# LSTM layer outputs kept by column residue instead of in row order

## The chip, the cores and the metric

The kernel runs on one core of one Trainium2 chip. The metric is device time in microseconds of one execution; each kernel is timed several times, and the median counts. TensorE (PE in the rows, PEld its weight loads), VectorE (DVE), ScalarE (ACT), GpSimd (POOL) and SyncE (SP) run their own instruction lists in order and meet only at semaphores.

## The reference

The input is 16 batches of 512 rows of 128 features. Four graph layers follow one another, each on the relu of a layer norm and with a residual. The change lies in the fourth: two graph convolutions, and then four small LSTMs whose windows get longer. LSTM `p` takes the rows of `h` in windows of `p`, runs over each window, and puts its last hidden state in the place of the window's last row; LSTM `p+1` reads the result.

```python
h = relu(einsum('ts,bsh->bth', adj, x @ Wg0 + bg0))
h = relu(einsum('ts,bsh->bth', adj, h @ Wg1 + bg1))
for p in range(1, MAX_SKIP + 1):            # 1, 2, 3, 4
    nw = Tv // p                            # Tv = 512
    wins = h[:, :nw * p, :].reshape(Bv * nw, p, Hd)
    last = _lstm_last(Wih[p - 1], Whh[p - 1], bih[p - 1], bhh[p - 1], wins)
    idx = jnp.arange(nw) * p + (p - 1)
    h = h.at[:, idx, :].set(last.reshape(Bv, nw, Hd))
# one step of _lstm_last; gates i, f, g, o
g = x_t @ Wih.T + h @ Whh.T + bias
c = sigmoid(f) * c + sigmoid(i) * tanh(g)
h = sigmoid(o) * tanh(c)
```

## The kernel before, in words

The first three layers are untouched by the change. The fourth is `phase_c`. Features lie on the 128 partitions, and the 512 rows of a batch are columns. Every matrix that TensorE reads is kept as two parts, `hi` and `lo` (`Split`), and a product is three matmuls: hi by hi, hi by lo, lo by hi (`split_matmul`, lines 42 to 44).

The work goes in four turns (`GROUPS`). A turn has two streams, 0 and 1, of two batches each (`PAIR`), with a set of four PSUM banks each, `bank_a` and `bank_b`, one bank for each gate. Within a turn the convolutions come first, and then 11 LSTM units (`UNITS`), always stream 0 and then stream 1 (`ORDER`): two units for p=1 (one batch each), then steps 0 to p-1 for p=2, 3 and 4, with both batches side by side. A unit is thus one step of one LSTM: 512 columns for p=1 and 2, 340 for p=3, 256 for p=4. Step 0 has three gates (no forget gate, the state being zero), the others four.

What a unit does, and where:

- TensorE (`lstm_step`): products with the inputs. `windows` picks the columns `t, t+p, t+2p, ...` of each batch out of `s.h`, so the matmul reads every p-th column. At steps after the first these products come ahead (lines 42 to 44), and the hidden state of the step before follows (`lstm_product`, lines 1621 to 1629), read from `s.step`, which is contiguous.
- ScalarE (lines 1535 and 1538): one activation for each gate out of PSUM, then the tanh of the cell.
- GpSimd (line 1571): input gate times candidate, at steps after the first.
- VectorE (`lstm_cell`, `lstm_h`): cell times forget gate and the sum (1724, 1727), or the one product at step 0 (1721); after the tanh `hi`, the full hidden state in place, and `lo` (1740, 1742, 1744). At the last step of a window `hi` and `lo` go back into `s.h`, to every p-th column.

Besides, VectorE normalises the next turn's input after unit 2 (line 182) and splits it after unit 4 (line 1695). After the last unit `whole_h` (line 1748) adds `hi` and `lo` of all 1024 columns, and TensorE transposes the sum (`out_rows_of`). If a turn follows, its first convolution (`conv_input`) stands ahead of those transposes in TensorE's list. Every engine's order is written out by hand. The storage of `s.agg` is free between the second convolution and the next turn's input, and `s.f`, the split input of the next turn, is the same storage.

## Time and profile before

| What | us |
|---|---|
| Median of three runs (lowest, highest) | 1276.42 (1275.62, 1278.59) |
| Profiled execution, span | 1274.9 |
| Busy: TensorE, VectorE, ScalarE, GpSimd | 1141.7, 896.8, 574.6, 148.1 |
| One turn of `phase_c`, 893.50 to 1025.00 | 131.50 |
| In it the LSTM units from p=2 on, 915.34 to 1000.45 | 85.11 |

The profiler follows one execution; its span runs from the first to the last instruction, and no other time is given for that execution. Times in the rows count from the span's start. A matmul's end is modelled, so neighbouring matmuls overlap on paper: what one costs in a row of matmuls is the distance between two starts. An idle time in brackets names what ended it.

### The profile page before, as it was taken

The page shows a single profiled execution, that of the slowest core. Times are in us where ns is not written, and L with a number is a line of the kernel's source. Part 1 is how long each engine was busy: PE and PEld are TensorE (multiplying, and loading weights), DVE is VectorE, ACT ScalarE, POOL GpSimd, SP SyncE. Part 2 cuts the span into 40 slices and gives each one's busy share as a digit, 9 for nine tenths or more (in the row PEclk, how much of TensorE's full clock was granted, in tenths as well). Part 3 has the DMA queues.
Part 4 walks back from the last instruction along what each step waited for, and adds up shares of the span by engine and source line. Part 5 has one row for each costly group of instructions (what it writes and reads, how often), then busy time and mean ns, then how long its engine had stood idle before and what let it go on. Part 6 is the DMA issues. An engine that isn't in the chain of part 4 may idle for free. (4 is left out here: it accounts for less than half of the span.)

```text
span 1274.9 us, 17309 instructions
## 1 busy us (share of the span) xinstructions
PE 1141.7 (90%) x5405; PEld 917.2 (72%) x5405; DVE 896.8 (70%) x2156; ACT 574.6 (45%) x1109; POOL 148.1 (12%) x154
## 2 busy tenths in 40 slices
PE   6899999999999999859955698999899989998997
PEld 5777777777777778747843585688568866886686
DVE  6736767677777767698879867657775677566556
ACT  2324353635353534343556535443544454435443
POOL 0001020101102010100024010110111110110011
PEclk9999999999999999888989898999999989999898
DMA  6000000000000000000000300001000100000001
GB/s 174 9 1 1 1 0 0 0 0 0 0 0 0 0 1 0 1 1 1 0 1 1 67 1 1 1 1 34 0 0 0 33 0 0 0 16 17 1 1 34
DMA packets 27543, 12.56 MB, mean 10 GB/s; under 512 B 7152, under 2 KB 26480, under 8 KB 27504
## 3 DMA queue, kind: packets, MB, share of 16 engines
q1 hardware_dynamic: 27504, 12.09, 3.7%
q8 instruction: 19, 0.31, 0.1%
q14 instruction: 20, 0.16, 0.0%
HBM read 7.89 MB, written 4.19 MB: 9 GB/s over the span
## 5 line engine op out<-in xcount | busy, mean ns | idle before, releaser
L1535 ACT ACTIVATE s_gates<-bank_b,gate_bias 128x512 f32<-128x512 f32 (+2 forms) x156 | 75.8, 564 | 55.1 <-PE bank_b L1627 54.8
L1535 ACT ACTIVATE s_gates<-bank_a,gate_bias 128x512 f32<-128x512 f32 (+2 forms) x156 | 75.7, 564 | 53.7 <-PE bank_a L1627 53.6
L165 POOL TENSOR_TENSOR ln_rstd<-ln_var,pow_half 128x8 f32<-128x8 f32 (+1 forms) x24 | 39.4, 1641 | 504.9 <-DVE ln_var L159 504.9
L1724 DVE TENSOR_TENSOR s_c<-s_c,s_gates 128x256 f32<-128x256 f32 (+2 forms) x48 | 42.4, 884 | 77.0 <-ACT s_gates L1535 77.0
L868 DVE TENSOR_TENSOR Y<-bank_a,Y 128x512 f32<-128x512 f32 x48 | 33.0, 688 | 87.9 <-PE bank_a L44 87.9
L1571 POOL TENSOR_TENSOR s_gates<-s_gates 128x256 f32<-128x256 f32 (+2 forms) x48 | 44.9, 935 | 396.4 <-ACT s_gates L1535 396.4
L1740 DVE TENSOR_TENSOR s_h_hi<-s_tc,s_gates 128x512 fp32r<-128x512 f32 (+2 forms) x88 | 50.5, 574 | 51.0 <-ACT s_tc L1538 51.0
L1538 ACT ACTIVATE s_tc<-s_c 128x512 f32<-128x512 f32 (+2 forms) x88 | 45.2, 514 | 86.2 <-DVE s_c L1727 52.0
L741 ACT ACTIVATE Y<-Y,neg_max 128x512 f32<-128x512 f32 x64 | 46.1, 721 | 79.0 <-DVE neg_max L909 76.9
L173 ACT ACTIVATE Y<-X,ln_shift,ln_rstd 128x128 f32 (+1 forms) x128 | 51.0, 482 | 34.9 <-POOL ln_shift L167 34.9
L572 PE MATMUL bank_b<-ident,Y 128*128 128x128 f32 x320 | 46.8, 283 | 15.4 <-DVE Y L929 8.3
L572 PE MATMUL bank_a<-ident,Y 128*128 128x128 f32 x384 | 54.1, 277 | 5.6 <-ACT Y L173 2.5
L42 PE MATMUL bank_a<-x_t_hi,R_hi 128*128 128x512 f32 x144 | 57.1, 397 | 0.0
L44 PE MATMUL bank_a<-x_t_hi,R_lo 128*128 128x512 f32 x144 | 57.0, 396 | 0.0
L43 PE MATMUL bank_a<-x_t_lo,R_hi 128*128 128x512 f32 x144 | 56.9, 395 | 0.0
L44 PE MATMUL bank_b<-s_h_hi,wih_t_lo 128*128 128x256 f32 (+2 forms) x120 | 55.1, 459 | 0.0
L43 PE MATMUL bank_b<-s_h_lo,wih_t_hi 128*128 128x256 f32 (+2 forms) x120 | 55.1, 459 | 0.0
L44 PE MATMUL bank_a<-s_h_hi,wih_t_lo 128*128 128x256 f32 (+2 forms) x120 | 55.0, 458 | 0.0
L43 PE MATMUL bank_a<-s_h_lo,wih_t_hi 128*128 128x256 f32 (+2 forms) x120 | 54.9, 458 | 0.0
L42 PE MATMUL bank_b<-s_h_hi,wih_t_hi 128*128 128x256 f32 (+2 forms) x120 | 54.8, 457 | 0.0
L42 PE MATMUL bank_a<-s_h_hi,wih_t_hi 128*128 128x256 f32 (+2 forms) x120 | 54.6, 455 | 0.0
L572 PEld LDWEIGHTS bank_b<-ident,Y 128*128 128x128 f32 x320 | 38.2, 145 | 21.7 <-DVE Y L929 11.9
(378 smaller groups left out, 3362.7 us busy)
## 6 DMA issues: line engine op xcount, KB each, us to landing
X<-in_x_dram SPq DMA_DIRECT2D x16, 256.0 KB, 4.7
out_dram<-X SPq DMA_DIRECT2D x16, 256.0 KB, 2.6
adj_rows<-in_adj_dram SPq DMA_DIRECT2D x1, 1024.0 KB, 5.9
lstm_raw<-in_L_gnn_Whh_dram SPq DMA_DIRECT2D x1, 768.0 KB, 7.9
w_raw<-in_L_gnn_W_dram SPq DMA_DIRECT2D x2, 128.0 KB, 2.2
wg_raw<-in_L_gnn_Wg_dram SPq DMA_DIRECT2D x2, 64.0 KB, 5.3
bg_raw<-in_L_gnn_bg_dram SPq DMA_DIRECT2D x2, 64.0 KB, 3.6
w_raw<-in_L_gnn_w_dram SPq DMA_DIRECT2D x1, 64.0 KB, 5.2
```

Of the source, the lines that this page charges most:

```text
L42: pe.matmul(out, w.hi, x.hi, start=start, stop=False, skip_group_check=shared)
L43: pe.matmul(out, w.hi, x.lo, start=False, stop=False, skip_group_check=shared)
L44: return pe.matmul(out, w.lo, x.hi, start=False, stop=stop, skip_group_check=shared)
L165: pool.tensor_tensor(rstd, self.var[:, :], pow_half[:, :], ALU.pow).then_inc(self.has_rstd, 1)
L173: last = act.activation(self.rows[:, k, b, :], self.tile(X, pair, k, b), ACT.Identity, bias=self.of_tile(self.shift, n, t), scale=self.of_ ...
L572: last = pe.transpose(bank[:, k * P:(k + 1) * P], tile, ident[:, :])
L741: act.activation(probs[:, nt, :], scores[:, nt, :], ACT.Exp, bias=neg_max[:, b, nt:nt + 1], scale=-1.0, accum_out=row_sum[:, b, nt:nt + 1] ...
L1535: act.activation(s.gates[:, g, 0:width], s.banks[g][:, 0:width], ACT.Tanh if g == CELL else ACT.Sigmoid, bias=gate_bias[:, p - 1, g:g + 1] ...
L1538: act.activation(s.tc[:, 0:width], s.c[:, 0:width], ACT.Tanh).then_inc(s.has_tc, 1)
L1571: pool.tensor_tensor(s.gates[:, CELL, 0:width], s.gates[:, INPUT, 0:width], s.gates[:, CELL, 0:width], ALU.mult).then_inc(s.added, 1)
L1724: dve.tensor_tensor(c, c, s.gates[:, FORGET, 0:width], ALU.mult).then_inc(s.kept, 1)
L1740: dve.tensor_tensor(hi, tc_w, o_w, ALU.mult).then_inc(s.h_hi, 1)
```

## The change

The hidden layer is no longer kept in row order once LSTM 1 is through. Instead:

- The output of p=1 goes to the storage of `s.agg` by halves: first the even rows of both batches, then the odd ones (`halves`). The two steps of p=2 then read 512 contiguous columns each.
- For p=3 and p=4 the layer is kept in twelve groups by the row's residue modulo 12 (`by_twelfth`). A group has 43 columns for each of the two batches, 86 in all, padded. Step t of p=3 reads the groups t, t+3, t+6, t+9, so four runs of 86 columns (344 instead of 340); p=4 reads three runs (258 instead of 256). Their last steps write such runs.
- p=2 ends with odd rows: VectorE writes them straight into the odd groups, and reads the tanh and the output gate with a step of six columns (`sixths`). The even rows, which p=2 leaves as they were, are copied from `s.agg` into the even groups by GpSimd (`evens`): two copies for each stream and turn, after the `lo` of unit 1.
- TensorE waits for the copies ahead of p=3, and ScalarE ahead of the next turn's split input, which overwrites `s.agg`.
- `whole_h` is two operations, one for each batch, that read the groups and write row order with a step of 12 columns.
- Four memsets ahead of the phase clear the two columns that `sixths` reads beyond the end.

The core of the diff (where `columns(...)[0] * columns(...)[1]` stood, `width_of(...)` stands now):

```diff
+    TWELFTHS = 12
+    RUN = -(-N // TWELFTHS)
+    SLOTS = PAIR * RUN
+    TAIL = 2
+    EVENS_AT = 1
...
-                self.rows = sb(ctx, n + "rows", [P, PAIR, KT, D])
-                self.h = sb_split(ctx, n + "h", [P, PAIR, N])
+                self.rows_of_all = sb(ctx, n + "rows", [P, TWELFTHS * SLOTS])
...
+                self.by_twelfth = sb_split(ctx, n + "h", [P, TWELFTHS * SLOTS])
+                self.h = self.by_twelfth[:, 0:PAIR * N].view("p (b n) -> p b n", b=PAIR)
                 self.agg = sb_split(ctx, n + "agg", [P, PAIR, N])
+                self.by_half = self.agg.view("p b n -> p (b n)")
...
-        def windows(part, unit):
-            _, _, bs, ts = columns(unit)
-            return part[:, bs, ts]
...
+        def width_of(unit):
+            return {1: N, 2: N, 3: TWELFTHS // 3 * SLOTS, 4: TWELFTHS // 4 * SLOTS}[unit[0]]
+
+        def inputs(s, part, unit):
+            p, t, b0, _ = unit
+            if p == 1:
+                return part(s.h)[:, b0, :]
+            if p == 2:
+                return part(s.by_half)[:, t * N:(t + 1) * N]
+            return part(s.by_twelfth).rearrange("p (f m) -> p f m", f=TWELFTHS)[:, t::p, :]
...
+        def halves(part, b):
+            return part.rearrange("p (e b j) -> p e b j", e=2, b=PAIR)[:, :, b, :]
+
+        def twelfths(part, odd):
+            of = part.rearrange("p (w o m) -> p w o m", o=2, m=SLOTS)[:, :, odd, :]
+            return of.rearrange("p w (b a) -> p w b a", b=PAIR)
+
+        def sixths(ap, offset):
+            return bass.AP(ap.tensor, ap.offset + offset, [ap.ap[0], [1, TWELFTHS // 2], [N // 2, PAIR], [TWELFTHS // 2, RUN]])
...
                     act.wait_ge(s.ln.has_rows, u + 1)
+                    wait_some(act, s.evens, 2 * u)
...
+                def evens(s, u):
+                    pool.wait_ge(s.h_lo, UN * u + EVENS_AT + 1)
+                    apart(pool, passed)
+                    pool.tensor_copy(twelfths(s.by_twelfth.hi, 0), sixths(as_f32(s.by_half.hi), 0)).then_inc(s.evens, 1)
+                    pool.tensor_copy(twelfths(s.by_twelfth.lo, 0), sixths(as_f32(s.by_half.lo), 0)).then_inc(s.evens, 1)
...
                     for s, n in ORDER:
+                        if n == EVENS_AT:
+                            evens(s, u)
                         if n in later:
                             lstm_product(s, u, n)
...
-                    x = Split(windows(s.h.hi, unit), windows(s.h.lo, unit))
+                    x = Split(inputs(s, lambda parts: parts.hi, unit), inputs(s, lambda parts: parts.lo, unit))
...
+                    if p == 3 and t == 0:
+                        pe.wait_ge(s.evens, 2 * u + 2)
...
-                    if t == p - 1:
-                        tc_w, o_w = by_batch(s.tc, unit), by_batch(s.gates[:, OUTPUT, :], unit)
-                        hi, lo = windows(s.h.hi, unit), windows(s.h.lo, unit)
+                    if t < p - 1:
+                        tc_w, o_w, hi, lo = tc, o, s.step.hi[:, 0:width], s.step.lo[:, 0:width]
+                    elif p == 1:
+                        tc_w, o_w = (ap.rearrange("p (j e) -> p e j", e=2) for ap in (tc, o))
+                        hi, lo = halves(s.by_half.hi, unit[2]), halves(s.by_half.lo, unit[2])
+                    elif p == 2:
+                        tc_w, o_w = sixths(s.tc, 0), sixths(s.gates_padded, OUTPUT * N)
+                        hi, lo = twelfths(s.by_twelfth.hi, 1), twelfths(s.by_twelfth.lo, 1)
                     else:
-                        tc_w, o_w, hi, lo = tc, o, s.step.hi[:, 0:width], s.step.lo[:, 0:width]
+                        tc_w, o_w = like_inputs(tc, unit), like_inputs(o, unit)
+                        hi = inputs(s, lambda parts: parts.hi, unit)
+                        lo = inputs(s, lambda parts: parts.lo, unit)
...
-                    dve.tensor_tensor(s.h_full, as_f32(s.h.hi[:, :, :]).rearrange("p b n -> p (b n)"),
-                                      as_f32(s.h.lo[:, :, :]).rearrange("p b n -> p (b n)"), ALU.add).then_inc(s.has_h_full, 1)
+                    for b in range(PAIR):
+                        of_b = lambda part: part.rearrange("p (f b a) -> p f b a", f=TWELFTHS, b=PAIR)[:, :, b, :]
+                        last = dve.tensor_tensor(s.h_full[:, b * TWELFTHS * RUN:(b + 1) * TWELFTHS * RUN].rearrange("p (a f) -> p f a", f=TWELFTHS),
+                                                 of_b(as_f32(s.by_twelfth.hi)), of_b(as_f32(s.by_twelfth.lo)), ALU.add)
+                    last.then_inc(s.has_h_full, 1)
```

How the change moves instructions stands below at two places. A row is line, operation, output and inputs by name, and shape. GpSimd, in the loop over turns, from the layer norm's last scale to the first products (of unit 3, p=2 step 1), before:

```order
L167 TENSOR_TENSOR s1_ln3_shift<-s1_ln3_neg_mean,s1_ln3_rstd 128x8
L1570 ISA
L1571 TENSOR_TENSOR s0_gates<-s0_gates 128x512
L1571 TENSOR_TENSOR s1_gates<-s1_gates 128x512
L1570 REGISTER_ALU
L1571 TENSOR_TENSOR s0_gates<-s0_gates 128x340
```

The same place of the changed kernel:

```order
L167 TENSOR_TENSOR s1_ln3_shift<-s1_ln3_neg_mean,s1_ln3_rstd 128x8
L1591 ISA
L1593 CAST s0_h_hi<-s0_agg_hi 128x6x86
L1594 CAST s0_h_lo<-s0_agg_lo 128x6x86
L1593 CAST s1_h_hi<-s1_agg_hi 128x6x86
L1594 CAST s1_h_lo<-s1_agg_lo 128x6x86
L1599 ISA
L1600 TENSOR_TENSOR s0_gates<-s0_gates 128x512
L1600 TENSOR_TENSOR s1_gates<-s1_gates 128x512
```

Four copies of 516 columns now stand ahead of the first product in GpSimd's list. VectorE, at the last unit of stream 0 (p=4, step 3), where the sum over the whole layer stands between the two streams, before:

```order
L1740 TENSOR_TENSOR s0_h_hi<-s0_tc,s0_gates 128x256
L1742 TENSOR_TENSOR s0_tc<-s0_tc,s0_gates 128x256
L1744 TENSOR_TENSOR s0_h_lo<-s0_tc,s0_h_hi 128x256
L1747 REGISTER_ALU
L1748 TENSOR_TENSOR s0_rows<-s0_h_hi,s0_h_lo 128x1024
L1724 TENSOR_TENSOR s1_c<-s1_c,s1_gates 128x256
```

And of the changed kernel:

```order
L1780 TENSOR_TENSOR s0_h_hi<-s0_tc,s0_gates 128x3x86
L1782 TENSOR_TENSOR s0_tc<-s0_tc,s0_gates 128x258
L1784 TENSOR_TENSOR s0_h_lo<-s0_tc,s0_h_hi 128x3x86
L1787 REGISTER_ALU
L1790 TENSOR_TENSOR s0_rows<-s0_h_hi,s0_h_lo 128x12x43 x2
L1757 TENSOR_TENSOR s1_c<-s1_c,s1_gates 128x258
```

The last step writes three runs of 86 columns, and the one sum of 1024 columns has become two of 516, in the same place of the list.

## Rows read from the trace of the kernel before

**Rows 1.** Head of the page: the whole profiled execution.
```profile
span 1274.9 us, 17309 instructions
```

**Rows 2.** Windows, one stretch: length, busy us (instructions) of PE, PEld, DVE, ACT, POOL; clock; DMA.
```profile
915.34:1000.45 85.11, 82.04 (x342) 63.70 (x343) 55.72 (x103) 40.87 (x85) 9.92 (x11) 0.94 0.00 0
```

**Rows 3.** Timeline of PE, p=2: start, us, engine, line, op, operands, count.
```profile
928.60 0.63 PE L44 MATMUL bank_a<-s_h_hi,wih_t_lo 128*128 128x512 f32 x1
929.06 0.41 PE L1623 MATMUL bank_a<-s_h_hi,whh_t_hi 128*128 128x512 f32 x1
929.30 0.39 PE L1624 MATMUL bank_a<-s_h_hi,whh_t_lo 128*128 128x512 f32 x1
929.53 0.39 PE L1623 MATMUL bank_a<-s_h_hi,whh_t_hi 128*128 128x512 f32 x1
```

**Rows 4.** Timeline of PE, p=3.
```profile
947.33 0.48 PE L42 MATMUL bank_a<-s_h_hi,wih_t_hi 128*128 128x340 f32 x1
...
950.64 0.48 PE L44 MATMUL bank_a<-s_h_hi,wih_t_lo 128*128 128x340 f32 x1
950.94 0.34 PE L1623 MATMUL bank_a<-s_h_hi,whh_t_hi 128*128 128x340 f32 x1
951.12 0.32 PE L1624 MATMUL bank_a<-s_h_hi,whh_t_lo 128*128 128x340 f32 x1
951.27 0.32 PE L1623 MATMUL bank_a<-s_h_hi,whh_t_hi 128*128 128x340 f32 x1
```

**Rows 5.** Timeline of PE, p=4.
```profile
977.77 0.41 PE L44 MATMUL bank_a<-s_h_hi,wih_t_lo 128*128 128x256 f32 x1
978.00 0.30 PE L1623 MATMUL bank_a<-s_h_hi,whh_t_hi 128*128 128x256 f32 x1
...
978.25 0.28 PE L1623 MATMUL bank_a<-s_h_hi,whh_t_hi 128*128 128x256 f32 x1
978.37 0.28 PE L1624 MATMUL bank_a<-s_h_hi,whh_t_lo 128*128 128x256 f32 x1
```

**Rows 6.** Windows of 4 us around the first matmuls of p=3.
```profile
946.00:950.00 4.00, 4.00 (x15) 3.79 (x14) 3.38 (x6) 2.74 (x5) 0.00 (x0) 0.57 0.00 0
950.00:954.00 4.00, 4.00 (x20) 3.32 (x19) 3.01 (x6) 3.19 (x6) 0.69 (x1) 1.00 0.00 0
```

**Rows 7.** Timeline of DVE, p=2 to p=4 of the same turn.
```profile
925.65 0.68 DVE L1721 TENSOR_TENSOR s_c<-s_gates 128x512 f32<-128x512 f32 x1
...
929.10 2.14 DVE L182 TENSOR_SCALAR s_rows<-X,s_ln_rstd,s_ln_shift 128x128 f32 x8
...
932.76 1.31 DVE L1724 TENSOR_TENSOR s_c<-s_c,s_gates 128x512 f32<-128x512 f32 x1 [1.52 <-ACT s_gates L1535]
...
936.95 0.69 DVE L1744 TENSOR_TENSOR s_h_lo<-s_tc,s_h_hi 128x512 fp32r<-128x512 f32 x1
...
952.11 1.22 DVE L1695 SCALAR_TENSOR_TENSOR s_agg_lo<-s_rows,s_agg_hi 128x1024 fp32r<-128x1024 f32 x1
...
959.29 0.89 DVE L1724 TENSOR_TENSOR s_c<-s_c,s_gates 128x340 f32<-128x340 f32 x1 [2.00 <-ACT s_gates L1535]
...
962.38 0.51 DVE L1744 TENSOR_TENSOR s_h_lo<-s_tc,s_h_hi 128x340 fp32r<-128x340 f32 x1
...
988.66 0.69 DVE L1724 TENSOR_TENSOR s_c<-s_c,s_gates 128x256 f32<-128x256 f32 x1 [1.14 <-ACT s_gates L1535]
...
991.21 0.42 DVE L1744 TENSOR_TENSOR s_h_lo<-s_tc,s_h_hi 128x256 fp32r<-128x256 f32 x1
...
998.72 0.62 DVE L1740 TENSOR_TENSOR s_h_hi<-s_tc,s_gates 128x256 fp32r<-128x256 f32 x1 [0.48 <-ACT s_tc L1538]
```

**Rows 8.** Timeline of POOL, first product of the turn.
```profile
932.22 1.30 POOL L1571 TENSOR_TENSOR s_gates<-s_gates 128x512 f32<-128x512 f32 x1 [33.24 <-ACT s_gates L1535]
```

**Rows 9.** Line 1748, the whole hidden state: count, ns min/median/max, forms.
```profile
L1748 DVE TENSOR_TENSOR s_rows<-s_h_hi,s_h_lo x8: 1224/1224/1226, 869.1 to 1267.4; 128x1024 f32<-128x1024 f32 x8
```

More of the change, by code:

```diff
@@ L1457, in __init__ @@
                 self.step = self.h1.view("p b k d -> p (b k d)")
-                self.gates = sb(ctx, n + "gates", [P, GATES, N])
+                self.gates_padded = sb(ctx, n + "gates", [P, GATES * N + TAIL])
+                self.gates = self.gates_padded[:, 0:GATES * N].rearrange("p (g n) -> p g n", g=GATES)
                 self.full = self.gates[:, 0:2, :]
                 self.c = sb(ctx, n + "c", [P, N])
-                self.tc = sb(ctx, n + "tc", [P, N])
-                self.h_full = self.rows[:, :, :, :].rearrange("p b k d -> p (b k d)")
+                self.tc = sb(ctx, n + "tc", [P, N + TAIL])
+                self.h_full = self.rows_of_all
                 self.ln = Norm(sb, ctx, sem, passed, n + "ln3", self.rows[:, :, :, :].rearrange("p b k d -> p k b d"), KT)
@@ L1486, in phase_c, with like_inputs @@
         streams = [Stream(s) for s in range(STREAMS)]
-        def columns(unit, q=None):
-            p, t, b0, b1 = unit
-            n = N // p
-            return n, b1 - b0, slice(b0, b1), slice(t, t + (n - 1) * p + 1, p)
-        def windows(part, unit):
-            _, _, bs, ts = columns(unit)
-            return part[:, bs, ts]
-        def by_batch(ap, unit):
-            n, nb, _, _ = columns(unit)
-            return ap[:, 0:nb * n].rearrange("p (b n) -> p b n", b=nb)
+        has_tail = sem("has_tail")
+        def width_of(unit):
[7 more added lines that the diff above has]
+            return part(s.by_twelfth).rearrange("p (f m) -> p f m", f=TWELFTHS)[:, t::p, :]
+        def like_inputs(ap, unit):
+            p = unit[0]
+            return ap if p < 3 else ap.rearrange("p (f m) -> p f m", m=SLOTS)
+        def halves(part, b):
[5 more added lines that the diff above has]
+            return bass.AP(ap.tensor, ap.offset + offset, [ap.ap[0], [1, TWELFTHS // 2], [N // 2, PAIR], [TWELFTHS // 2, RUN]])
         UN = len(UNITS)
@@ L1527, in lstm_step @@
                     p, t, _, _ = UNITS[n]
-                    width = columns(UNITS[n])[0] * columns(UNITS[n])[1]
+                    width = width_of(UNITS[n])
                     if n == 0:
@@ L1566, in _ @@
             def _(pool):
+                def evens(s, u):
[3 more added lines that the diff above has]
+                    pool.tensor_copy(twelfths(s.by_twelfth.lo, 0), sixths(as_f32(s.by_half.lo), 0)).then_inc(s.evens, 1)
                 def lstm_product(s, u, n):
-                    width = columns(UNITS[n])[0] * columns(UNITS[n])[1]
+                    width = width_of(UNITS[n])
                     pool.wait_ge(s.gates_read, READS * u + before[n] + 2)
@@ L1633, in lstm_step @@
                     p, t, b0, b1 = unit
-                    width = columns(unit)[0] * columns(unit)[1]
-                    x = Split(windows(s.h.hi, unit), windows(s.h.lo, unit))
+                    width = width_of(unit)
+                    x = Split(inputs(s, lambda parts: parts.hi, unit), inputs(s, lambda parts: parts.lo, unit))
                     w_x = lambda g: wih_t[:, p - 1, g * P:(g + 1) * P]
                     w_h = lambda g: whh_t[:, p - 2, g * P:(g + 1) * P]
-                    out_x = lambda g: by_batch(s.banks[g], unit)
+                    out_x = lambda g: like_inputs(s.banks[g][:, 0:width], unit)
                     out_h = lambda g: s.banks[g][:, 0:width]
@@ L1715, in lstm_cell @@
                 def lstm_cell(s, u, n):
-                    width = columns(UNITS[n])[0] * columns(UNITS[n])[1]
+                    width = width_of(UNITS[n])
                     t = UNITS[n][1]
@@ L1731, in lstm_h @@
                     p, t, _, _ = unit
[L1732 removed]
+                    width = width_of(unit)
                     tc, o = s.tc[:, 0:width], s.gates[:, OUTPUT, 0:width]
[L1734 to L1738 removed]
+                    if t < p - 1:
[6 more added lines that the diff above has]
+                        hi, lo = twelfths(s.by_twelfth.hi, 1), twelfths(s.by_twelfth.lo, 1)
+                    else:
+                        tc_w, o_w = like_inputs(tc, unit), like_inputs(o, unit)
+                        hi = inputs(s, lambda parts: parts.hi, unit)
+                        lo = inputs(s, lambda parts: parts.lo, unit)
                     dve.wait_ge(s.has_tc, UN * u + n + 1)
@@ L1786, in turn @@
                         x3(s, u)
+                for s in streams:
+                    dve.memset(s.tc[:, N:N + TAIL], 0.0)
+                    dve.memset(s.gates_padded[:, GATES * N:GATES * N + TAIL], 0.0).then_inc(has_tail, 1)
+                dve.wait_ge(has_tail, STREAMS)
                 for s in streams:
```

5 lines of the change are left out of this document (3 added, 2 removed).

## The prediction

> **What bounds the kernel now.** I read the page's head first: the profiled execution spans 1274.9 us [rows 1], 1.5 us under the 1276.42 us median of the three runs. I sum against that span and add 1.5 us at the end. Next I cut one turn (two streams, the second of the four) and in it the LSTM units from window length 2 on, which the change touches. In that stretch TensorE is busy 82.04 of 85.11 us and VectorE 55.72 [rows 2]: TensorE bounds it, with 3.1 us idle.
>
> Then the timeline, for the distance from one matmul's start to the next. The products with the inputs, which read every p-th column, come every 0.46 us for 512 columns; the products with the hidden state, as wide but contiguous, every 0.23 [rows 3]. For p=3 it is 0.30 against 0.15 [rows 4], for p=4 0.23 against 0.12 [rows 5]. So a step of 8 to 16 bytes doubles a matmul. It isn't the clock: a strided matmul of 340 columns lasts 0.48 us at 947.33 as at 950.64 [rows 4], while the granted clock is 0.57 and 1.00 in those windows [rows 6].
>
> **Removed: the strided reads.** A turn has 42 of them at p=2 (9 of each stream at step 0, 12 at each later step), 66 at p=3, 90 at p=4. They lose 0.23, 0.15 and 0.11 us: 9.7 + 9.9 + 9.9 = 29.5 us a turn, 118 in four. The four (two) columns of padding add under 0.01 us each. That is TensorE's saving, and not all of it can be had.
>
> **What is late next: VectorE's written order.** It takes cell, tanh wait, hi, tanh times output, lo of one stream's unit, then the other's, with nothing between. From the timeline [rows 7], start to end:
> - p=2, step 0: 929.10 - 925.65 = 3.45, and then the next turn's normalisation, 2.14: 5.6 us.
> - p=2, step 1: 932.76 to 936.95 + 0.69 = 4.88 us.
> - p=3, later steps: 959.29 to 962.38 + 0.51 = 3.60. Step 0 has one cell operation less (0.89 and a gap of 0.04) and the 1.22 us split of the next input: 3.9.
> - p=4, later steps: 988.66 to 991.21 + 0.42 = 2.97. Step 0, without the first 0.73: 2.2.
>
> TensorE's new time per unit is 9 or 24 contiguous matmuls: 2.1 and 5.5 at p=2, 1.4 and 3.7 at p=3, 1.1 and 2.9 at p=4. The larger of the two engines for the nine units: 5.6, 5.7 (step 1 of p=2, with the strided reads below), 3.9, twice 3.7, 2.2, three times 3.0: 33.8, for two streams 67.6 us instead of 85.1. **Gain 17.5 us a turn**, where TensorE alone would give 29.5.
>
> **Added on VectorE.** Length 1 now reads with a step of 8 bytes and writes contiguously. The lo of p=2 before reads and writes at 8 bytes in 0.69 us, as long as the contiguous cell operation's 0.68 [rows 7]: nothing. The last steps of p=3 and p=4 lose their strided writes, a little gain that stands nowhere in the maximum. Step 1 of p=2 now reads both operands at 24 bytes. The nearest row is the 16-byte one: 256 columns in 0.62 against 0.42 [rows 7], 0.78 ns a column, so 516 columns +0.40 us for hi and for lo: the 5.7 above. Lower end: nothing; upper: two strided operands cost twice, +0.80 each. The whole hidden state was one operation of 1.22 us [rows 9] and is now two of 516 columns written at 48 bytes: 2 x (0.69 + 0.40) = 2.18, +0.96. In three turns the next input's convolution on TensorE covers it; in the last turn nothing does, so 2 x 0.96 = 1.9 us. Ends: 0.1 and 3.5 us.
>
> The Trainium skill (Advanced Engine Details and Errata, SBUF Cachelines) has lines of 16 bytes and wants two hits in each for full speed. VectorE's rows agree (8 bytes free, 16 dear); TensorE's do not, which pays double at 8 bytes already [rows 3]. By the page p=2 would gain nothing and the sum be some 9 us later; the measured rows decide.
>
> **Added on GpSimd.** Four copies a turn of 516 columns, read at 24 bytes, before the first product of the turn (the order shown with the change). No copy is in the trace. The nearest row is the product of 512 columns, 1.30 us [rows 8]; a copy reads one operand instead of two, but strided, so I take 1.3. Ends: 0.7 (half) and 2.6 (double). They are off TensorE's path: what waits for them is p=3 at step 0, and behind them on GpSimd the product of p=2, step 1; both stand behind two units of 5.6 us on VectorE. What they cost comes through VectorE. The product runs from 932.22 to 933.52 [rows 8]; VectorE's operation, begun at 932.76, lasts 1.31 instead of 0.69 [rows 7]: it stands still until GpSimd ends. While the copies run VectorE has only such two-operand work. So 5.2 us a turn, less VectorE's own tanh waits in two units (3.45 - 4 x 0.69 = 0.7 each): **3.8 us a turn**. Ends: 0, if copies don't block, and 9.
>
> The Trainium skill (GPSIMD Engine Reference, Performance pitfalls for Q7 kernels) puts half as much again on reads whose step is over 8 bytes. No row here shows it; applied to the 1.30 us row it would make an estimated 1.95 a copy and the sum 16 x 0.65 = 10 us later.
>
> **Two smaller debits.** Of the 3.1 us of idle I keep 1.0: a new window length still waits for the last h of the one before. And after such a gap the clock is low for most of a 4 us window (0.57, [rows 6]), which hurt nothing while matmuls were strided, since these last the same; contiguous ones should double at the lower of the two levels, 1.2 of 2.4 GHz. A mean of 0.57 is 3.4 of 4 us at the lower level, where half, 1.7 us of work, is lost. VectorE covers part: I take 1.2 us a turn; ends 0 and 4.
>
> **The sum.** 17.5 - 3.8 - 1.0 - 1.2 = 11.5 us a turn, 46.0 in four. The last turn has no normalisation and no split on VectorE: 2 x 2.14 + 2 x 1.2 = 6.7 more. Less 1.9 for the whole hidden state and 0.3 for four memsets of two columns (between nothing and four times the 0.42 us of 256 columns, [rows 7]; they are nearest to nothing): 50.5. 1274.9 - 50.5 + 1.5 = **1226 us**.
>
> **The rivals.**
> - *The cover holds better.* Copies don't stop VectorE and its strided reads are free: 15 + 3 us more gain, **1208**. For it: a copy has one operand, and the rows show only two-operand work blocking. Against: the steps are wider than any row.
> - *Copies as strided as VectorE's writes.* If the step slows GpSimd in VectorE's proportion, 0.62 to 0.42 [rows 7], a copy is 1.92 us and the time 10 us later, **1236**. For it speaks the rule of the GPSIMD page above; against, that the 1.30 us row reads a second operand, which a copy hasn't.
> - *Copies dear.* At 2.6 us each, 16 x 1.3 = 21 us, and VectorE's strided reads doubled, 8 us: **1255**. From 1.3 + 50/16 = 4.4 us a copy on, the kernel would be slower; at 5.5 it gives 1276 + 16 x 1.1 = 1294.
> - *Slower: runs of 86 columns are no cheaper than single strided columns.* p=3 and p=4 now read four or three runs, whose borders fall anywhere; every contiguous row here is one run. If a border cost what the step cost, only p=2 would gain, 12.4 to 11.3 us a stream, 2.2 a turn, against 3.8 for copies: with the last turn, about 5 us more, **1281**. It decides only when the runs give back nine tenths of the 0.15 and 0.11 us. Against: 4 borders in 344 columns.
> - *Clock low throughout.* If VectorE's pace left TensorE so idle that it stayed at the lower level, its contiguous matmuls (198 on inputs, 30.4 us a turn, and 144 on hidden states, 21.3) would take 103 us instead of 85.1: 4 x 18 more, **1348**. Against: 0.94 over the whole stretch now [rows 2], with two gaps.
>
> **How the numbers follow.** Forecast 0.42, good cover 0.17, copies of 1.92 us 0.16, dear copies 0.16, copies beyond 4.4 us 0.02, dear run borders 0.04, low clock 0.01, a gain eaten up to nothing 0.02. The skill's lines of 16 bytes get none, since [rows 3] speak against them. The forecast's own range, from the ends of the small debits, is 1216 to 1237; the range takes in the good cover and the dear copies, 1205 to 1257. A measurement of this kernel tells 0.2% (2.6 us) from no change: faster 0.91, same 0.02, slower 0.07.
>
> **What would show it.** Right: matmuls 0.15 and 0.12 us apart in p=3 and p=4; a p=4 unit of a stream every 3.0 us instead of 4.2, with TensorE idle and VectorE without a gap beyond the tanh wait; VectorE's operations beside the copies stretched; a turn of about 120 us. Wrong: copies far from 1.3 us, VectorE idle while TensorE is full in p=4, or strided reads on VectorE far from 1.1 us.

## The result, and the profile after

The changed kernel takes 1220.88 us (median of four runs, 1218.44 to 1220.89) against 1276.99 for the kernel before, measured beside it: a ratio of 0.9553, 95% interval 0.954 to 0.9567. That is 56 us less; the forecast was 1226 and 50.5 less, in a range of 1205 to 1257. In the repeat it took 1220.56 us, ratio 0.955 (0.9537 to 0.9563).

The head of the page, and the busy times (share of the span, instructions), answer to [rows 1]:

```profile
span 1216.5 us, 17357 instructions
...
PE 1061.5 (87%) x5405; PEld 881.3 (72%) x5405; DVE 918.7 (76%) x2168; ACT 569.0 (47%) x1109; POOL 175.8 (14%) x170
```

TensorE's busy time falls by 80 us, VectorE's rises by 22. The same stretch as in [rows 2], from the first matmul of p=2 in the second turn to the last one of p=4, in the view of windows (length, busy us of PE, PEld, DVE, ACT, POOL, clock, DMA):

```profile
902.48:973.00 70.52, 61.30 (x342) 54.95 (x343) 59.13 (x100) 38.94 (x84) 17.72 (x15) 0.89 0.00 0
```

It is 70.52 us long instead of 85.11: 14.6 us less. TensorE now idles 9 us in it, where it idled 3. VectorE's 59.13 us, with some 10 of waits for the tanh, nearly fill it.

The timeline of TensorE in the same turn answers to [rows 3 to 5]:

```profile
909.31 0.39 PE L42 MATMUL bank_a<-s_agg_hi,wih_t_hi 128*128 128x512 f32 x1
909.54 0.39 PE L43 MATMUL bank_a<-s_agg_lo,wih_t_hi 128*128 128x512 f32 x1
...
942.07 0.33 PE L43 MATMUL bank_a<-s_h_lo,wih_t_hi 128*128 128x344 f32 x1
942.24 0.32 PE L44 MATMUL bank_a<-s_h_hi,wih_t_lo 128*128 128x344 f32 x1
...
970.17 0.29 PE L44 MATMUL bank_b<-s_h_hi,wih_t_lo 128*128 128x258 f32 x1
970.30 0.28 PE L42 MATMUL bank_b<-s_h_hi,wih_t_hi 128*128 128x258 f32 x1
```

Products with inputs come 0.23, 0.16 to 0.17 and 0.12 to 0.13 us apart, as the contiguous products with hidden states did, where they were 0.46, 0.30 and 0.23. Three or four runs of 86 columns cost about 0.01 us more than one run.

VectorE's timeline answers to [rows 7]. L1754, L1757 and L1760 are the cell, L1780, L1782 and L1784 `hi`, tanh times output and `lo`, L1790 the sum over the whole layer:

```profile
905.18 0.89 DVE L1780 TENSOR_TENSOR s_agg_hi<-s_tc,s_gates 128x512 fp32r<-128x512 f32 x1 [0.70 <-ACT s_tc L1561]
906.10 1.52 DVE L1782 TENSOR_TENSOR s_tc<-s_tc,s_gates 128x512 f32<-128x512 f32 x1
...
908.27 0.68 DVE L1754 TENSOR_TENSOR s_c<-s_gates 128x512 f32<-128x512 f32 x1
...
910.57 1.59 DVE L1782 TENSOR_TENSOR s_tc<-s_tc,s_gates 128x512 f32<-128x512 f32 x1
...
917.70 1.67 DVE L1784 TENSOR_TENSOR s_h_lo<-s_tc,s_h_hi 128x512 fp32r<-128x512 f32 x1
...
921.33 0.68 DVE L1757 TENSOR_TENSOR s_c<-s_c,s_gates 128x512 f32<-128x512 f32 x1
...
923.44 1.08 DVE L1780 TENSOR_TENSOR s_h_hi<-s_tc,s_gates 128x516 fp32r<-128x516 f32 x1 [0.69 <-ACT s_tc L1561]
...
931.09 1.12 DVE L1784 TENSOR_TENSOR s_h_lo<-s_tc,s_h_hi 128x516 fp32r<-128x516 f32 x1
932.11 0.53 DVE L1754 TENSOR_TENSOR s_c<-s_gates 128x344 f32<-128x344 f32 x1
...
939.60 1.25 DVE L1757 TENSOR_TENSOR s_c<-s_c,s_gates 128x344 f32<-128x344 f32 x1
...
954.79 0.42 DVE L1754 TENSOR_TENSOR s_c<-s_gates 128x258 f32<-128x258 f32 x1
...
959.14 0.97 DVE L1757 TENSOR_TENSOR s_c<-s_c,s_gates 128x258 f32<-128x258 f32 x1
...
961.99 0.88 DVE L1784 TENSOR_TENSOR s_h_lo<-s_tc,s_h_hi 128x258 fp32r<-128x258 f32 x1
962.78 0.42 DVE L1757 TENSOR_TENSOR s_c<-s_c,s_gates 128x258 f32<-128x258 f32 x1
...
965.88 0.42 DVE L1757 TENSOR_TENSOR s_c<-s_c,s_gates 128x258 f32<-128x258 f32 x1
...
975.27 2.06 DVE L1790 TENSOR_TENSOR s_rows<-s_h_hi,s_h_lo 128x516 f32<-128x516 f32 x2
...
979.45 0.43 DVE L1784 TENSOR_TENSOR s_h_lo<-s_tc,s_h_hi 128x258 fp32r<-128x258 f32 x1
```

And GpSimd's timeline, which answers to [rows 8]; L165 marks the turn, L1593 and L1594 are the copies, L1600 the products:

```profile
879.33 1.64 POOL L165 TENSOR_TENSOR s_ln_rstd<-s_ln_var,pow_half 128x8 f32<-128x8 f32 x1 [21.22 <-DVE s_ln_var L159]
...
904.05 1.47 POOL L1593 CAST s_h_hi<-s_agg_hi 128x516 fp32r<-128x516 f32 x1 [17.90 <-DVE s_agg_lo L1784]
905.43 1.64 POOL L1594 CAST s_h_lo<-s_agg_lo 128x516 fp32r<-128x516 f32 x1
...
909.93 1.68 POOL L1594 CAST s_h_lo<-s_agg_lo 128x516 fp32r<-128x516 f32 x1
917.44 1.38 POOL L1600 TENSOR_TENSOR s_gates<-s_gates 128x512 f32<-128x512 f32 x1 [5.84 <-ACT s_gates L1558]
...
938.80 1.68 POOL L1600 TENSOR_TENSOR s_gates<-s_gates 128x344 f32<-128x344 f32 x1 [12.42 <-ACT s_gates L1558]
...
961.84 0.74 POOL L1600 TENSOR_TENSOR s_gates<-s_gates 128x258 f32<-128x258 f32 x1 [2.02 <-ACT s_gates L1558]
...
996.17 1.64 POOL L165 TENSOR_TENSOR s_ln_rstd<-s_ln_var,pow_half 128x8 f32<-128x8 f32 x1 [21.22 <-DVE s_ln_var L159]
```

A turn takes 996.17 - 879.33 = 116.8 us instead of 131.4 (892.17 to 1023.61, the same operation before). Four things are to be seen. In this turn VectorE goes through its list with no gap but the tanh waits: a p=4 unit starts every 3.10 us (962.78, 965.88). Beside the copies, 904.05 to 907.1 and 908.51 to 911.6, VectorE's multiplications last 0.89 and 1.52 or 1.59 us instead of 0.69. And at p=4 it is now `lo`, 0.88 instead of 0.43 us (961.99), that runs into the other stream's GpSimd product (961.84 to 962.58), where before it was the cell's multiplication (0.69 at 988.66 in [rows 7], 0.42 here at 962.78). And the hold goes both ways: GpSimd's product at 938.80, begun while VectorE's split of the next input runs (938.47, 1.22 us), lasts 1.68 us, where the next of the same width, begun at 942.88, lasts 0.94. So the two engines meet not only at semaphores, and a duration on GpSimd can hold time in which VectorE was at work.

In the view of waits, VectorE's for ScalarE's gates at the cell's first operation have almost gone, first before and then after (us, times, longest):

```profile
DVE s_c L1724 <- ACT s_gates L1535: 77.0, 44, 5.0
...
DVE s_c L1757 <- ACT s_gates L1558: 4.3, 6, 1.4
```

These are 4.3 us in six waits over the whole kernel, where they were 77.0 us in 44.

### The profile page after: what moved, and what is told of

Its sections match the earlier page's. It is cut to its first block and busy times, and to the rows that moved or that the text cites. A ratio compares the mean times of both kernels' runs of the same rounds, so it can differ in the third digit from the quotient of the medians.

```text
span 1216.5 us, 17357 instructions
## 1 busy us (share of the span) xinstructions
PE 1061.5 (87%) x5405; PEld 881.3 (72%) x5405; DVE 918.7 (76%) x2168; ACT 569.0 (47%) x1109; POOL 175.8 (14%) x170
## 5 line engine op out<-in xcount | busy, mean ns | idle before, releaser
L165 POOL TENSOR_TENSOR ln_rstd<-ln_var,pow_half 128x8 f32<-128x8 f32 (+1 forms) x24 | 39.4, 1640 | 504.5 <-DVE ln_var L159 504.5
L1600 POOL TENSOR_TENSOR s_gates<-s_gates 128x258 f32<-128x258 f32 (+2 forms) x48 | 48.3, 1007 | 202.4 <-ACT s_gates L1558 202.4
L1780 DVE TENSOR_TENSOR s_h_hi<-s_tc,s_gates 128x258 fp32r<-128x258 f32 (+3 forms) x72 | 41.2, 572 | 40.1 <-ACT s_tc L1561 40.1
L1784 DVE TENSOR_TENSOR s_h_lo<-s_tc,s_h_hi 128x258 fp32r<-128x258 f32 (+3 forms) x72 | 61.4, 852 | 2.5
L1782 DVE TENSOR_TENSOR s_tc<-s_tc,s_gates 128x512 f32<-128x512 f32 (+2 forms) x88 | 55.2, 627 | 3.0
L729 ACT ACTIVATE probs_t_hi<-bank_b 128x512 fp32r<-128x512 f32 x48 | 27.1, 600 | 56.9 <-PE bank_b L572 56.9
L572 PEld LDWEIGHTS bank_a<-ident,Y 128*128 128x128 f32 x384 | 44.7, 142 | 10.4 <-issue 2.7
L42 PE MATMUL bank_a<-at_hi,g_rows_hi 128*128 128x512 f32 x128 | 50.9, 398 | 0.0
L44 PE MATMUL bank_a<-at_hi,g_rows_lo 128*128 128x512 f32 x128 | 50.7, 396 | 0.0
L43 PE MATMUL bank_a<-at_lo,g_rows_hi 128*128 128x512 f32 x128 | 50.6, 395 | 0.0
```

The lines of the kernel that those rows point to most:

```text
L42: pe.matmul(out, w.hi, x.hi, start=start, stop=False, skip_group_check=shared)
L43: pe.matmul(out, w.hi, x.lo, start=False, stop=False, skip_group_check=shared)
L44: return pe.matmul(out, w.lo, x.hi, start=False, stop=stop, skip_group_check=shared)
L572: last = pe.transpose(bank[:, k * P:(k + 1) * P], tile, ident[:, :])
L1600: pool.tensor_tensor(s.gates[:, CELL, 0:width], s.gates[:, INPUT, 0:width], s.gates[:, CELL, 0:width], ALU.mult).then_inc(s.added, 1)
L1780: dve.tensor_tensor(hi, tc_w, o_w, ALU.mult).then_inc(s.h_hi, 1)
```

## The experiments

My theory was that VectorE's written order, lengthened wherever GpSimd's work holds it, now sets the pace from p=2 on. The rivals: TensorE still bounds; the clock behind TensorE's gaps costs time; VectorE's strided operations are exposed in every turn. In all, with the ratios to the kernel before:

| Run | Median us | Ratio, 95% interval |
|---|---|---|
| changed kernel, first and again | 1220.88, 1220.56 | 0.9553 (0.954 to 0.9567), 0.955 (0.9537 to 0.9563) |
| no copies | 1210.81 | 0.9477 (0.9457 to 0.9498) |
| before, contiguous reads on TensorE | 1205.77 | 0.9437 (0.942 to 0.9454) |
| copies on ScalarE, behind the tanh | 1214.53 | 0.951 (0.9491 to 0.9529) |
| the same, ahead of a later tanh | 1211.32 | 0.9485 (0.9472 to 0.9498) |
| products on VectorE | 1211.56 | 0.9483 (0.9469 to 0.9498) |
| copies on ScalarE, products on VectorE | 1206.27 | 0.9444 (0.9427 to 0.946) |
| contiguous step 1 of p=2 | 1213.25 | 0.95 (0.9486 to 0.9515) |
| contiguous sums | 1217.49 | 0.9529 (0.9516 to 0.9542) |
| busy gap, 36 matmuls | 1221.39 | 0.958 (0.9564 to 0.9596) |
| busy gap, 16 matmuls | 1220.47 | 0.9555 (0.9542 to 0.9568) |
| contiguous copies | 1211.87 | 0.9494 (0.948 to 0.9509) |

**TensorE's part alone.**

```diff
-                    x = Split(windows(s.h.hi, unit), windows(s.h.lo, unit))
+                    x = s.h[:, b0:b1, 0:N // p]
```

> The kernel before, in which TensorE's input products of p=2 to p=4 read the first 512, 340 or 256 columns instead of every p-th one; which rows enter the windows is thus left out, and nothing else is touched. It is TensorE's part of the change alone: no copies, no strided reads on VectorE, the whole hidden state in one operation. Theory (VectorE's order is next): much less than TensorE's 29.5 us a turn comes out; 1205 to 1213, that is 64 to 72 us under the kernel before, and 8 to 16 us under the changed kernel, which is what the change's own additions cost. Rival A (TensorE bounds throughout, the 118 us of the sum come out whole): about 1159. Rival B (additions cost nothing): 1220 to 1222, as the changed kernel.

It came out at 1205.77, 71.6 us under the kernel before and 15.1 under the changed one: the theory. The turn, by GpSimd's timeline of this run:

```profile
877.22 1.64 POOL L165 TENSOR_TENSOR s_ln_rstd<-s_ln_var,pow_half 128x8 f32<-128x8 f32 x1 [21.05 <-DVE s_ln_var L159]
...
991.53 1.64 POOL L165 TENSOR_TENSOR s_ln_rstd<-s_ln_var,pow_half 128x8 f32<-128x8 f32 x1 [21.03 <-DVE s_ln_var L159]
```

That is 114.3 us, 17.1 less than the 131.4 before, where TensorE's saved matmul time is 29.5; in the turn ahead of it, by the same marks, it is 115.5 for 132.0, 16.5 less. The prediction's 17.5 for VectorE's order is this number. So two fifths of what TensorE saves can't be had, because VectorE is next; and the change pays 15 us for getting the reads contiguous by rearranging the data.

**The copies.** Without them, without TensorE's wait for them, and without ScalarE's (not shown):

```diff
-                        if n == EVENS_AT:
-                            evens(s, u)
...
-                    if p == 3 and t == 0:
-                        pe.wait_ge(s.evens, 2 * u + 2)
```

> The changed kernel without GpSimd's four copies a turn and without the two waits for them; it leaves out the copying of the even rows. Theory (VectorE's written order sets the pace from p=2 on, and a copy lengthens VectorE's two-operand work beside it): the trace of the changed kernel shows VectorE stretched by about 2.1 us a turn beside the copies, 8.5 us in four turns, and the prediction had 3.8 a turn, 15 us; expected 1206 to 1213 instead of 1220.9, with tanh-times-gate back at 0.69 us and `lo` at 0.69 everywhere in p=2 step 0. Rival A (TensorE still bounds the stretch): no change, 1220 to 1222. Rival B (TensorE's new wait ahead of p=3 also costs): under 1203.

1210.81, 10.1 us less: theory, and not rival A. One part of it failed: `lo` at p=2 step 0 is not back at 0.69 us everywhere, but still lasts 1.67 once in each of the first three turns, since GpSimd's product goes on falling on it. Then on another engine, as two activations that copy (their definition, and the call taken from GpSimd's list, are not shown):

```diff
                         lstm_step(s, u, n)
+                        if n == EVENS_AT + 1:
+                            evens(s, u)
```

> The changed kernel with the copies of the even rows on ScalarE, behind its tanh of unit 2 (p=2 step 0), instead of on GpSimd. Theory (a copy costs because GpSimd's work holds VectorE's): VectorE is no longer stretched in p=2 step 0, and ScalarE, 47% busy, has room; 1203 to 1212. Rival A (the copies cost nothing where they are): 1220 to 1222, or above if ScalarE's gates come late behind the copies (four of about 0.6 to 1 us a turn: up to 4 us a turn, 1237).

1214.53: less than the changed kernel, but above the forecast. My reading was that GpSimd's first product, in its timeline of this run,

```profile
915.88 1.29 POOL L1608 TENSOR_TENSOR s_gates<-s_gates 128x512 f32<-128x512 f32 x1 [31.43 <-ACT s_gates L1558]
```

now falls on VectorE's normalisation, which has 3.27 us here, and 2.13 beside no product:

```profile
914.49 3.27 DVE L182 TENSOR_SCALAR s_rows<-X,s_ln_rstd,s_ln_shift 128x128 f32 x8
```

The product came late because ScalarE did its copies ahead of the gates that the product reads. The collision is there, but it isn't what the run lost: a turn takes 116.2 us in this run and 116.0 without copies, where the product falls on `lo` instead. The same copies were then put where ScalarE idles:

```diff
+                    if n == EVENS_AT + 2:
+                        evens(s, u)
                     act.wait_ge(s.has_c, UN * u + n + 1)
                     act.activation(s.tc[:, 0:width], s.c[:, 0:width], ACT.Tanh)
```

> The variant with the copies on ScalarE once more, but between its gates and its tanh of unit 3 (p=2 step 1), where ScalarE idles 2.2 and 2.9 us, instead of behind the tanh of unit 2. In the first variant (1214.5) ScalarE did its copies ahead of the gates of unit 3, GpSimd's product came 3.2 us later than without copies, and stretched VectorE's normalisation from 2.13 to 3.27 us instead of `lo`. Theory (what was missing to the variant without any copies, 1210.8, is that collision and the later gates): 1209 to 1213. Rival (a copy costs on ScalarE wherever it stands): 1213.5 to 1216.

1211.32, as without any copies: in that place they cost nothing that can be measured. Against the place behind the tanh the first two turns give next to nothing (116.0 to 116.1 us instead of 116.2). In the profiles the difference lies in the last turn, which has no normalisation: there VectorE waits 1.22 us for ScalarE's gates at p=2 (1141.20) with the copies in the first place and not in the second; and at p=4 it waits 1.46 us behind matmuls at a lower granted clock (see below), where the second place has no such wait. That the place is worth the 3.2 us between the medians is not shown.

**The products.** Moved to VectorE, first with the copies on ScalarE, then alone:

```diff
-                        if n in later:
-                            lstm_product(s, u, n)
...
                     dve.wait_ge(s.gates_read, READS * u + before[n] + 2)
+                    dve.tensor_tensor(s.gates[:, CELL, 0:width], s.gates[:, INPUT, 0:width], s.gates[:, CELL, 0:width],
+                                      ALU.mult).then_inc(s.added, 1)
```

> The same with GpSimd's product (input gate times candidate) on VectorE as well, ahead of its sum for the cell, in the twelve units a turn that have it. GpSimd then does nothing in the LSTM units. Theory (the other stream's GpSimd product doubles VectorE's `lo`, 0.88 instead of 0.43 us at p=4, 1.13 instead of 0.52 at p=3, and the cell's sum waits for GpSimd's 1.3 us): the products take VectorE about 12 x 0.5 = 6 us a turn, and the stretch that ends is 10 x 0.5 and more, with the waits for the product; 1194 to 1203, at least 4 us under the variant with the copies alone on ScalarE. Rival (VectorE bounds by its busy time, and the stretch is only a wait that comes out elsewhere): 24 us above that variant, about 1230.

> The changed kernel with GpSimd's product alone on VectorE, the copies of the even rows left on GpSimd. Theory (VectorE pays 24 us for the products, gets back about the same from `lo` and the cell's product that are no longer stretched, and gains because a stream's cell no longer waits for GpSimd): 8 us below the changed kernel, as the step from the variant with copies on ScalarE (1214.5) to the one with both (1206.3); 1211 to 1214. Rival (that step came from ScalarE's copies, which collide with nothing once the product has gone): 1217 to 1222.

1206.27 and 1211.56. The first is 8.3 us under its own mark (the copies on ScalarE, 1214.53), the second 9.0 under the changed kernel's repeat, so the rivals fall; 1206.27 is 3.3 above its 1194 to 1203, as its mark was 2.5 above its 1203 to 1212. VectorE's timeline of the first, one p=4 unit:

```profile
954.74 0.42 DVE L1762 TENSOR_TENSOR s_gates<-s_gates 128x258 f32<-128x258 f32 x1
955.07 0.42 DVE L1765 TENSOR_TENSOR s_c<-s_c,s_gates 128x258 f32<-128x258 f32 x1
...
957.71 0.42 DVE L1762 TENSOR_TENSOR s_gates<-s_gates 128x258 f32<-128x258 f32 x1
```

Six operations of 0.43 us instead of five of which one lasts 0.88: the unit starts every 2.97 us instead of 3.10. An operation given to VectorE takes no more from it than GpSimd's took by holding it. This version beats both kernels: 14.6 us under the changed one, 71.1 under the one before (ratio 0.9444).

**VectorE's strided reads and writes.** Step 1 of p=2 read contiguously (with two more columns of padding), and the sums written contiguously:

```diff
-                        tc_w, o_w = sixths(s.tc, 0), sixths(s.gates_padded, OUTPUT * N)
+                        tc_w, o_w = (ap[:, 0:6 * SLOTS].rearrange("p (w b a) -> p w b a", w=6, b=PAIR) for ap in (s.tc, s.gates_padded[:, OUTPUT * N:]))
```

> The changed kernel, in which VectorE's `hi` and `lo` at p=2 step 1 read the tanh and the output gate as 516 contiguous columns instead of with a step of six; the odd rows thereby land in other places, so p=3 and p=4 work on rows in another order. Theory (VectorE's order sets the pace, so its strided reads cost what they are longer): from 1.09 and 1.11 us to 0.69 each, 0.8 us a stream, 1.6 a turn; 1213 to 1216 instead of 1220.9. Rival (TensorE, or the wait for its first matmuls of p=3, ends last there): 1220 to 1222.

1213.25, about 7 us less, as by the theory. Grouped by line and shape, `lo` and `hi` of that step in this run (1538 and 1090 ns in the changed kernel):

```profile
L1784 DVE TENSOR_TENSOR s_h_lo<-s_tc,s_h_hi 128x516 fp32r<-128x516 f32 x8 | 8.4, 1054 | 0.3
...
L1780 DVE TENSOR_TENSOR s_h_hi<-s_tc,s_gates 128x516 fp32r<-128x516 f32 x8 | 5.6, 696 | 5.6 <-ACT s_tc L1561 5.6
```

```diff
-                        last = dve.tensor_tensor(s.h_full[:, b * TWELFTHS * RUN:(b + 1) * TWELFTHS * RUN].rearrange("p (a f) -> p f a", f=TWELFTHS),
+                        last = dve.tensor_tensor(s.h_full[:, b * TWELFTHS * RUN:(b + 1) * TWELFTHS * RUN].rearrange("p (f a) -> p f a", f=TWELFTHS),
```

> The changed kernel, in which the two sums over the whole hidden state write their result in the order of the groups instead of in row order, with a step of 12 columns; the rows of the output thus come in another order. Theory (the prediction's: exposed in the last turn alone, because the next turn's convolution covers it in the others): each pair from 2.05 to about 1.4 us, 1.3 us in all, 1219 to 1221. Rival (it lies on VectorE's path in every turn): 1.3 us in each of four turns, 1215 to 1217.

1217.49 is below the theory's range and above the rival's, and the intervals of this run and of the changed kernel touch: the times don't decide. The trace speaks for the theory. A pair of sums takes 1.30 us instead of 2.06, from its start to the next operation's 1.22 instead of 1.90, so that a turn's two pairs save 1.3 us. But within a turn VectorE then waits longer for the next turn's convolution: 2.05 us ahead of its next `lo`, where the changed kernel waits 0.98, which takes 1.1 of the 1.3 back. In the last turn, where no convolution follows, the two pairs save 1.2 us. Together that is 1.9.

```profile
986.67 0.69 DVE L1734 TENSOR_TENSOR s_agg_lo<-bank_b,s_agg_hi 128x512 fp32r<-128x512 f32 x1 [2.05 <-ACT s_agg_hi L1542]
```

**The clock.** In the changed kernel TensorE waits 4.64 us ahead of p=2, and in the window behind that wait the granted clock is 0.50, the lower level, 1.2 GHz. Contiguous matmuls go at about half the rate there:

```profile
902.00:906.00 4.00, 3.52 (x8) 2.82 (x9) 3.23 (x5) 2.19 (x5) 1.95 (x2) 0.50 0.00 0
```

```profile
902.48 0.80 PE L1654 MATMUL bank_a<-s_agg_hi,wih_t_hi 128*128 128x512 f32 x1 [4.64 <-DVE s_agg_hi L1780]
903.08 0.63 PE L1655 MATMUL bank_a<-s_agg_hi,wih_t_lo 128*128 128x512 f32 x1
903.50 0.63 PE L1654 MATMUL bank_a<-s_agg_hi,wih_t_hi 128*128 128x512 f32 x1
```

They are 0.42 us apart, not 0.23. To see what that costs, TensorE was kept busy in the gap:

```diff
                         lstm_step(s, u, n)
+                        if (s, n) == (streams[1], 1):
+                            keep_warm(pe, s.banks[FORGET], ident, 36)
```

> The changed kernel with 36 more matmuls on TensorE, behind its work for unit 1 of stream 1, where it waits some 4.6 us for the first hidden state; they only keep it busy there. Theory (VectorE covers the half clock of the matmuls behind the gap): the granted clock behind the gap rises from 0.50 towards 1.00, the matmuls of p=2 step 0 go from 0.43 to 0.23 us apart, and the time stays at 1219 to 1223. Rival (the low clock costs 1.2 us a turn, as the prediction has it): 1216 or less. Should the added matmuls run into the next ones: above 1223.

1221.39, but the 36 matmuls took 8.2 us and pushed the first ones of p=2 back, so two things are mixed in it. With 16, beside a repeat of the changed kernel as it is:

> The changed kernel with 16 added matmuls in TensorE's 4.6 us gap ahead of p=2 instead of 36; those 36 took 8.2 us and put the first matmuls of p=2 some 3 us later, so their result mixed two things. At 8.2/36 = 0.23 us each, 16 take 3.65 us and end before the gap does. Theory (the half clock behind the gap is covered by VectorE): the matmuls behind it go 0.23 us apart, and the time is the changed kernel's own within 1.5 us. Rival (it costs 1.2 us a turn or more): lower by 3.5 to 5 us.

> The changed kernel itself, on the same chip and in the same rounds as the next three, as the mark for differences of a few microseconds (the variants with contiguous sums and with a busy TensorE gap came out 3.4 below and 0.5 above the first measurement, of another chip). Theory and rivals alike: 1218 to 1222. Were it 1217 or less, the 3.4 us of the contiguous sums would be a difference of the chips.

1220.47 against 1220.56. TensorE's timeline with 16, behind the gap, and the clock of that window:

```profile
902.45 0.40 PE L1655 MATMUL bank_a<-s_agg_hi,wih_t_lo 128*128 128x512 f32 x1
902.69 0.40 PE L1654 MATMUL bank_a<-s_agg_hi,wih_t_hi 128*128 128x512 f32 x1
```

```profile
900.00:904.00 4.00, 2.94 (x18) 2.31 (x17) 3.23 (x6) 2.37 (x4) 0.32 (x1) 1.00 0.00 0
```

The clock is 1.00, the upper level, the matmuls are 0.24 us apart, and nothing is gained: VectorE covers the slow ones at this gap.

That holds for this gap alone. TensorE also waits ahead of p=4, 0.71 and 1.51 us for VectorE's last `lo` and `hi` of p=3. In the turn shown the clock stays at 1.00 behind that. In the turn ahead of it, it is at the lower level for most of the window; the matmuls of 258 columns go 0.21 us apart instead of 0.12, and VectorE waits for the gates that come of them. The windows of both turns, and in the first of them TensorE's and VectorE's timelines:

```profile
836.00:840.00 4.00, 3.93 (x20) 3.97 (x21) 2.95 (x7) 2.46 (x7) 0.00 (x0) 0.57 0.00 0
953.50:957.50 4.00, 3.54 (x27) 3.36 (x28) 3.26 (x8) 2.42 (x8) 0.00 (x0) 1.00 0.00 0
```

```profile
836.79 0.42 PE L1654 MATMUL bank_b<-s_h_hi,wih_t_hi 128*128 128x258 f32 x1
837.00 0.42 PE L1655 MATMUL bank_b<-s_h_hi,wih_t_lo 128*128 128x258 f32 x1
...
842.48 0.70 DVE L1757 TENSOR_TENSOR s_c<-s_c,s_gates 128x258 f32<-128x258 f32 x1 [1.10 <-ACT s_gates L1558]
```

In the first three turns this wait is 1.10, 0 and 1.40 us, in the repeat's profile 2.24, 0.87 and 1.39. So the clock does cost time, about 1.2 us a turn in the mean, at a gap which no run filled; why it falls in one turn and not in the other is open. It is also what makes turns of one kernel differ. Less this wait, the first two turns take 116.7 to 117.0 us in the changed kernel and its repeat, 114.6 without copies, 115.3 and 115.6 with the contiguous step 1 of p=2, 116.7 with contiguous sums, and 113.3 and 113.5 with TensorE's part alone. By this a turn's copies cost some 2.2 us, which is what VectorE's operations lose beside them (0.2 + 0.8 + 0.2 + 0.9 = 2.1).

**The copies' step.** Read contiguously, `lo` like `hi`:

```diff
-                    pool.tensor_copy(twelfths(s.by_twelfth.hi, 0), sixths(as_f32(s.by_half.hi), 0)).then_inc(s.evens, 1)
+                    pool.tensor_copy(twelfths(s.by_twelfth.hi, 0), as_f32(s.by_half.hi)[:, 0:6 * SLOTS].rearrange("p (w b a) -> p w b a", w=6, b=PAIR)).then_inc(s.evens, 1)
```

> The changed kernel, in which GpSimd's copies read 516 contiguous columns instead of with a step of six; which rows are copied is thus changed. It measures what the step costs on GpSimd. If the step slows GpSimd as it does VectorE (0.62 to 0.42 us), the copies go from 1.45 and 1.65 us to about 1.0 and 1.1, and the time falls by up to 4 x 0.5 = 2 us a turn, 1213 to 1218; if it costs nothing there, the copies stay at 1.45 and 1.65, and the time at 1218 to 1222. The theory of the pace doesn't decide between these; it says that of a shorter copy about what VectorE's stretched operations lose comes out in the time.

1211.87, lower than either case expected. The copies, grouped by line and shape:

```profile
L1593 POOL CAST s_h_hi<-s_agg_hi 128x516 fp32r<-128x516 f32 x8 | 7.3, 912 | 106.9 <-DVE s_agg_lo L1784 106.9
L1594 POOL CAST s_h_lo<-s_agg_lo 128x516 fp32r<-128x516 f32 x8 | 4.9, 615 | 0.0
```

0.91 and 0.62 us instead of 1.45 and 1.65: the step was most of the copies' price, and with it gone little of the 10.1 us remains. These durations hold waits for VectorE, too. The first copy of each pair starts 0.25 us into a cell operation of VectorE in both kernels, and the contiguous one lasts 0.91; the second lies for the most part in VectorE's tanh wait, and 0.62 is thus the copy by itself. If the cell operation holds the strided one as long, by 0.3 us, it takes an estimated 1.1 to 1.2 us by itself, not quite twice the contiguous one. In the 1.65 of the second strided copy VectorE's `hi` runs.

## Why the prediction was right, and where it was off

The mechanism held: TensorE's matmuls came down by half, VectorE's written order became the pace, and about half of the 118 us that TensorE saves was had. Point by point:

- **The strided reads** were sized rightly, to about 0.01 us a matmul, in all three lengths. The rival that run borders cost as much as a step (1281 us) is out.
- **VectorE's order.** Forecast and measured, both streams, from one first cell operation to the next (908.27, 921.33, 932.11, 939.60, 954.79, 959.14, and 979.88 less the 1.89 us up to 977.16 that the sum takes):

| Units | Forecast | Measured |
|---|---|---|
| p=2 step 0 | 11.2 | 13.06 |
| p=2 step 1 | 11.4 | 10.78 |
| p=3 step 0 | 7.8 | 7.49 |
| p=3 steps 1, 2 | 14.8 | 15.19 |
| p=4 step 0 | 4.4 | 4.35 |
| p=4 steps 1 to 3 | 18.0 | 18.85 |
| sum | 67.6 | 69.72 |

  In the two other turns of this profile that have a next input, and in the three of the repeat, the sum is 69.7 to 69.9 too, once the wait behind the low clock at p=4 is taken off. The 13.06 hold 1.1 of the copies and 1.0 of a product that falls on `lo` at 917.70. That is the step which the prediction didn't have: it took the products' hold from the rows of before, where it lay on the cell. Once TensorE is faster the product starts earlier, mostly on the other stream's `lo`, and holds it for 0.98 (917.70), 0.61 (p=3) and 0.45 us (961.99), where it held the cell for 0.62, 0.38 and 0.27 [rows 7].
- **Added on VectorE.** 1.09 us was forecast for the reads at 24 bytes, and 1.08 to 1.12 was measured (923.44, 931.09). 2.18 us was forecast for the two sums, 2.06 measured. The step at 8 bytes of p=1 is free. The Trainium skill (Advanced Engine Details and Errata, SBUF Cachelines) has lines of 16 bytes and wants two hits in each, which a step of 8 bytes has: VectorE's rows agree, TensorE's don't, since p=2 did gain, from 0.46 to 0.23 us a matmul.
- **Added on GpSimd.** 1.3 us a copy was forecast; they took 1.45 and 1.65. 3.8 us a turn through VectorE's hold was forecast; beside the copies its operations lost 0.2 + 0.8 + 0.2 + 0.9 = 2.1 us, since a part of each copy ran beside VectorE's tanh wait and its cell operation's end, and the copies' whole price was 10.1 us by the medians, 2.5 a turn, where the forecast has 15. The Trainium skill (GPSIMD Engine Reference, Performance pitfalls for Q7 kernels) adds half to reads with such a step, which would make an estimated 0.93 us of the contiguous 0.62. The trace has more, an estimated 1.1 to 1.2 by itself; the rest of the 1.45 and 1.65 is VectorE's work. My 1.3 came near by luck, since errors offset: a contiguous copy of one operand is half the two-operand product that I took it from, the step nearly doubles it, and VectorE's hold on GpSimd stood in no term.
- **The small debits**, 1.0 of idle and 1.2 of clock a turn. The idle was wrong: it is there in TensorE's trace, and where the clock stays up VectorE covers it. The clock was right in size, but with some luck: VectorE covers the gap ahead of p=2, as the run with 16 added matmuls shows, and the cost falls behind the gap ahead of p=4, 0 to 2.24 us and 1.2 in the mean of six turns.
- **The last turn** was to give 6.7 - 1.9 = 4.8 us more than the others. Taken from VectorE's first cell operation of a turn to that of the next, or to the end of the span (774.29, 906.31, 1037.75, 1168.11 and 1274.9 before; 775.65, 893.46, 1010.30, 1126.97 and 1216.5 after), the four turns give 14.2, 14.6, 13.7 and 17.3 us, and in the repeat's profile 13.1, 13.6, 13.6 and 17.2: 3.1 and 3.8 more in the last. Without the normalisation and the split VectorE has so little between its units there that it waits for gates at p=3, 1.25 us and three times 0.2.

The terms together, in the turn shown: for VectorE's order with the copies 67.6 + 3.8 = 71.4 us were forecast, and 69.7 + 1.0 measured (the other half of what the copies cost falls in the last unit of p=1); with the 2.2 of idle and clock that is 2.9 of the 3.1 us by which this turn's 14.6 exceed the forecast's 11.5. It is a turn in which the clock stayed up at p=4; the six turns average 13.8. In the 69.7 two things offset each other: the products leave the cell, and they hold `lo` for longer. The shorter last steps at p=3 and p=4 were in the 67.6 already, which took its lengths from units that aren't last steps. `hi` and `lo` last 0.52 and 0.43 us there, where 0.62 to 0.63 stands with strided writes in the run of TensorE's part alone, 1.2 us a turn.

What the change pays for its layout, 15.1 us, comes out of the runs piece by piece: 10.1 copies, 7.6 reads at 24 bytes, 1.9 (by the trace) to 3.4 (by the medians) sums, less 4.7 for the shorter last steps: 14.9 to 16.4. These are differences of medians whose runs spread over 2 to 5 us, so that part of the agreement is chance.
